# Eight-core audio tower in one launch: rounding on VectorE by a maximum, every low part on GpSimd

**Profiler page.** How to read it: one execution, slowest core, us unless ns; L and a number is a source line. 1 busy time by engine, 2 the same in 40 slices (tenths; PEclk the granted TensorE clock), 3 DMA queues, 4 the chain that set the end, 5 groups by cost and what they waited for, 6 DMA issues and landing times.

```text
span 308.6 us, 6819 instructions; the slowest of 8 cores (304.6 to 308.6 us)
## 1 busy us (share of the span) xinstructions
PE 286.1 (93%) x2511; PEld 259.3 (84%) x2511; DVE 258.3 (84%) x593; ACT 218.1 (71%) x444; POOL 192.3 (62%) x236
## 2 busy tenths in 40 slices
PE   7799688998999999999998999999999999899990
PEld 3688558698998988998997889899899988699990
DVE  3556997789999999999899999989999863578885
ACT  2446765947897887787878778697787877937440
POOL 7364005978566787766677766667475544257895
PEclk9759776579999999999999999999999999999997
DMA  6823000000000000000000000000000000000003
GB/s 166 254 69 69 2 0 2 0 3 0 2 0 2 0 4 2 0 2 0 2 0 3 0 3 0 3 2 0 3 0 2 1 2 0 2 3 0 2 6 60
DMA packets 6517, 5.19 MB, mean 17 GB/s; under 512 B 4589, under 2 KB 5973, under 8 KB 6485
## 3 DMA queue, kind: packets, MB, share of 16 engines
q1 hardware_dynamic: 5753, 4.19, 5.2%
q10 hardware_dynamic: 732, 0.58, 0.9%
HBM read 3.24 MB, written 0.51 MB: 12 GB/s over the span
## 4 chain that ended last, share of the span: by engine, by line
PE 58%; DVE 21%; issue 8%; POOL 7%; DMA 3%; ACT 2%; ACTq 0%; DVEq 0%; POOLq 0%
PE ps L1066 27%; PE ps L988 7%; PE ps L1081 6%; POOL Fl L1564 5%; DVE fx L1763 4%; DVE Fh L1772 4%; PE ps L1096 4%; DMA xt<-in_x 3%; DVE nmax L1859 2%; PE ps L1019 2%; PE ps L1013 2%; PE ps L985 1%; PE ps L1014 1%; PE ps L1044 1%; PE ps L1184 1%
## 5 line engine op out<-in xcount | busy, mean ns | idle before, releaser
L1564 POOL TENSOR_TENSOR Fl<-fx,Fh 128x496 fp32r<-128x496 f32 x81 | 103.3, 1281 | 62.1 <-DVE Fh L1772 59.0
L1066 PE MATMUL ps<-fkh,Fh 128*124 128x248 f32 x384 | 72.5, 298 | 0.6 <-ACT Fh L1421 0.3
L1763 DVE SCALAR_TENSOR_TENSOR fx<-fg,mix,ps 128x496 f32<-128x496 f32 x96 | 68.8, 720 | 2.0 <-ACT ps L1281 1.9
L1066 PE MATMUL ps<-fkh,Fl 128*124 128x248 f32 x384 | 66.7, 282 | 3.0 <-POOL Fl L1564 3.0
L1281 ACT ACTIVATE ps<-fq,mix 128x496 f32<-128x496 f32 x96 | 65.2, 682 | 1.3 <-DVE fx L1763 1.1
L1066 PE MATMUL ps<-fkl,Fh 128*124 128x248 f32 x384 | 65.8, 281 | 0.0
L1345 ACT ACTIVATE prob<-ps,nmax 124x248 f32<-124x248 f32 x128 | 52.7, 465 | 14.5 <-DVE nmax L1859 14.3
L1066 PEld LDWEIGHTS ps<-fkh,Fh 128*124 128x124 f32 x384 | 54.9, 190 | 3.6 <-issue 1.4
L1066 PEld LDWEIGHTS ps<-fkh,Fl 128*124 128x124 f32 x384 | 53.9, 188 | 4.5 <-POOL Fl L1564 4.5
L1772 DVE CAST Fh<-fx 128x496 fp32r<-128x496 f32 x90 | 55.2, 613 | 0.0
L1066 PEld LDWEIGHTS ps<-fkl,Fh 128*124 128x124 f32 x384 | 54.2, 189 | 0.0
(11 more groups left out here) (261 smaller groups left out, 497.1 us busy)
## 6 DMA issues: line engine op xcount, KB each, us to landing
xt<-in_x SPq DMA_DIRECT2D x3, 224.0 KB, 6.0
late<-in_late SPq DMA_DIRECT2D x1, 644.0 KB, 10.0
oT<-in_wall SPq DMA_DIRECT2D x1, 520.0 KB, 10.7
zs<-zh SPq DMA_DIRECT2D x8, 62.0 KB, 2.1
zs<-zl SPq DMA_DIRECT2D x8, 62.0 KB, 2.1
out_dram<-h_all SPq DMA_DIRECT2D x4, 112.0 KB
wf<-in_wf SPq DMA_DIRECT2D x1, 416.0 KB, 8.6
weights<-in_weights SPq DMA_DIRECT2D x1, 256.0 KB, 6.7
```

What stands on the lines that cost most here:

```text
L1066: mm = pe.matmul(dst, F_[:, u % 2, o, ft, b * N + t * NT:b * N + (t + 1) * NT], k_[:, par, ft, b * N:(b + 1) * N], start=n == 0, stop=n == ...
L1564: gp.tensor_tensor(Fl[:, u % 2, o, ft, :], fx[:, k % 4], Fh[:, u % 2, o, ft, :].bitcast(F32), ALU.subtract).then_inc(lo_ready[True], 1)
L1763: nv.scalar_tensor_tensor(out=fx[:, k % 4], in0=fg[:, (par + shift) % 2, ft, :], scalar=mix[:, 1, ft, head:head + 1], in1=part(n), op0=ALU ...
```

**Starting point.**

| | us |
|---|---|
| median of three runs (lowest, highest) | 308.37 (308.33, 311.05) |
| profiled execution: span of the slowest core, number 4 | 308.6 |
| spans of the eight cores | 304.6 to 308.6 |

**Patch.**

- `high` and `split_k` on VectorE no longer copy: they take a `tensor_reduce` with the maximum over a last axis of one element, which writes the same values in the rounded type.
- GpSimd makes all low parts, tile 2 of each unit too, and the low part of q (`low_q`, in slot 2); one semaphore `lo_ready` counts the low parts.
- The expansions of `mbh` and `mbl` for pair 1 stand in slots 1, 3 and 5 of pair 0, and those for pair p + 2 in slots 7, 9 and 15 of pair p, behind a wait for the last G product of pair p + 1's tasks. Each third of them counts on `mb_ready`, and each G task waits for its third.
- GpSimd's fills stand in slots 3 and 9, its low parts of k in slots 10, 11 and 13; ahead of `low_q` and the fills it waits for its own low parts. VectorE's two late roundings of k go from slots 11 and 12 to 10 and 11.
- Second layernorm: GpSimd computes the negative mean from the sum; VectorE's variance is the bare sum of squares, written to `var2`, and ScalarE's root takes the factor 1/64 and the epsilon as scale and bias (`root`). Two small copies on GpSimd go.

The diff, cut to its core:

```diff
+        FIRST_EXPAND_AT, EXPAND_AT = (1, 3, 5), (T_G3 + 1, T_G3 + 3, NS - 1)
+        LOW_Q, UNIT_Q, UNIT_K, LOW_K2, LOW_K1, LOW_K3 = T_Q3, T_Q3 + 1, T_K3, FEATURES, FEATURES + 1, FEATURES + 3
...
-        ON_POOL = (0, 1, 3, 4, 5)
-        POOL_ALONE = 2
-        def is_on_pool(p, k):
-            return k % TILES in ON_POOL or (p, k) == (0, POOL_ALONE)
-        def lows(p, k, on_pool):
-            share = len(ON_POOL) if on_pool else TILES - len(ON_POOL)
-            moved = int((p, k) >= (0, POOL_ALONE)) * (1 if on_pool else -1)
-            return moved + share * (UNITS * p + k // TILES) + sum((j in ON_POOL) == on_pool for j in range(k % TILES + 1))
+        def lows_taken(p, s):
+            return min(TILES * UNITS * p + tile_stepped(s), ALL_TILES)
...
+                        if q and k in (T_G1, T_G2, T_G3):
+                            pe.wait_ge(mb_ready, 3 * (q - 1) + k - T_G1 + 1)
                         if k == T_G1:
-                            if q:
-                                pe.wait_ge(mb_ready, q)
                             pe.wait_ge(qs_ready, q) if q else pe.wait_ge(rest_free, RESTS_TAKEN[R_QS])
...
+                    def root(at):
+                        nc.scalar.activation(var2[:, at], var2[:, at], ACT.Sqrt, bias=ln_eps[0:NT], scale=1.0 / C
+                                             ).then_inc(std_ready2, 1)
...
-                            act.wait_ge(var2_kept, NP - 1)
-                            done = slice(0, 4 * (NP - 1))
-                            nc.scalar.activation(var2[:, done], var2[:, done], ACT.Sqrt).then_inc(std_ready2, 1)
+                            act.wait_ge(var2_ready, NP - 1)
+                            root(slice(0, 4 * (NP - 1)))
...
-                        if exists and is_on_pool(p, k):
+                        if exists:
                             pool.wait_ge(hi_ready, n + 1)
                             gp.tensor_tensor(Fl[:, u % 2, o, ft, :], fx[:, k % 4], Fh[:, u % 2, o, ft, :].bitcast(F32),
-                                             ALU.subtract).then_inc(lo_ready[True], 1)
+                                             ALU.subtract).then_inc(lo_ready, 1)
...
-                        if third == 2:
-                            ins.then_inc(mb_ready, 1)
+                        ins.then_inc(mb_ready, 1)
...
+                    def low_q(q):
+                        pool.wait_ge(qs_high, q + 1)
+                        gp.tensor_tensor(qs[C:], qa[C:], qs[C:].bitcast(F32), ALU.subtract).then_inc(qs_ready, 1)
+                        pool.wait_ge(qs_ready, q)
+                    def beside(p, s, q, par):
+                        if s == LOW_Q:
+                            pool.wait_ge(lo_ready, lows_taken(p, s))
+                            low_q(q)
+                        if s == UNIT_Q:
+                            pool.wait_ge(lo_ready, lows_taken(p, s))
+                            pool.wait_ge(side_free, task_base(p) + T_Q3 + 1)
+                            fill_unit(2 * q + 1, fq[:, par, 1, :])
+                        if s == UNIT_K:
+                            pool.wait_ge(lo_ready, lows_taken(p, s))
+                            pool.wait_ge(side_free, task_base(p) + T_K3 + 1)
+                            fill_unit(2 * q + 2, kx[:, 2, :])
+                        if s == LOW_K2:
                             low_k(q, par, 1, 0, 1)
+                        if s == LOW_K1:
+                            low_k(q, par, 0, 2, 2)
+                        if s == LOW_K3:
+                            low_k(q, par, 2, 1, 3)
                     def slot(p, par, s, first, last):
                         S = NS * p + s
                         steps(p, s, lambda p, k: low(p, k - 1, par))
-                        if s < 3 and not last:
-                            expand(p + 1, s)
-                        slot_task(p, par, s, first, last, feature, lambda *_: None)
-                        if s == FEATURES + 2 and not last:
-                            low_k(p + 1, 1 - par, 0, 2, 2)
-                        if s == FEATURES + 3 and not last:
-                            low_k(p + 1, 1 - par, 2, 1, 3)
+                        if not last:
+                            beside(p, s, p + 1, 1 - par)
+                        if first and s in FIRST_EXPAND_AT:
+                            expand(p + 1, FIRST_EXPAND_AT.index(s))
+                        if p + 2 < NP and s in EXPAND_AT:
+                            pool.wait_ge(side_ready, task_base(p) + T_G3 + 1)
+                            expand(p + 2, EXPAND_AT.index(s))
                         if not first and s == first_finish(last) + FINISH - 1:
                             center(p - 1)
-                        if not first and s == first_finish(last) + FINISH + 1:
-                            keep_variance(p - 1)
                         if last and s >= NS - 3:
                             scale_z2(s - (NS - 3))
                     def center(q):
+                        pool.wait_ge(hsum_ready, q + 1)
+                        gp.tensor_scalar(mean2[:, tiles(q)], hsum[:], -1.0 / C, None, ALU.mult).then_inc(mean2_ready, 1)
                         pool.wait_ge(mean2_ready, q + 1)
-                        gp.tensor_tensor(hc[:], hn[:], stat2[:, 1, :].unsqueeze(2).broadcast_to([NT, 4, C]),
+                        gp.tensor_tensor(hc[:], hn[:], mean2[:, tiles(q)].unsqueeze(2).broadcast_to([NT, 4, C]),
                                          ALU.add).then_inc(hc_ready, 1)
-                        gp.tensor_copy(mean2[:, tiles(q)], stat2[:, 1, :])
-                    def keep_variance(q):
-                        pool.wait_ge(var2_ready, q + 1)
-                        gp.tensor_copy(var2[:, tiles(q)], stat2[:, 3, :]).then_inc(var2_kept, 1)
...
+                    def rounded(dst, src):
+                        return nv.tensor_reduce(dst, src.unsqueeze(2), AX.X, ALU.max)
                     def mixed(p, k, par):
                         n, exists, shift, u, o, ft = tile_of(p, k)
...
                             dve.wait_ge(part_ready, n + 1)
                             if n >= 4:
-                                dve.wait_ge(lo_ready[is_on_pool(p, k - 4)], lows(p, k - 4, is_on_pool(p, k - 4)))
+                                dve.wait_ge(lo_ready, n - 3)
...
-                            nv.tensor_copy(Fh[:, u % 2, o, ft, :], fx[:, k % 4]).then_inc(hi_ready, 1)
-                    def low(p, k, par):
-                        n, exists, shift, u, o, ft = tile_of(p, k)
-                        if exists and not is_on_pool(p, k):
-                            dve.wait_ge(hi_ready, n + 1)
-                            nv.tensor_tensor(Fl[:, u % 2, o, ft, :], fx[:, k % 4], Fh[:, u % 2, o, ft, :].bitcast(F32),
-                                             ALU.subtract).then_inc(lo_ready[False], 1)
+                            rounded(Fh[:, u % 2, o, ft, :], fx[:, k % 4]).then_inc(hi_ready, 1)
                     def step(p, k, par):
                         mixed(p, k, par)
-                        low(p, k - 2, par)
                         high(p, k - 1, par)
                     def split_k(q, par, n, ft):
-                        nv.tensor_copy(fkh[:, par, ft, :], kx[:, n]).then_inc(kh_ready, 1)
+                        rounded(fkh[:, par, ft, :], kx[:, n]).then_inc(kh_ready, 1)
...
-                        if k == T_Q2:
-                            nv.tensor_tensor(qs[C:], qa[C:], qs[C:].bitcast(F32), ALU.subtract).then_inc(qs_ready, 1)
...
-                            nv.tensor_reduce(stat2[:, 0, :], hn[:], AX.X, ALU.add).then_inc(hsum_ready, 1)
-                            dve.wait_ge(hsum_ready, q + 1)
-                            nv.tensor_scalar(stat2[:, 1, :], stat2[:, 0, :], -1.0 / C, None, ALU.mult
-                                             ).then_inc(mean2_ready, 1)
+                            nv.tensor_reduce(hsum[:], hn[:], AX.X, ALU.add).then_inc(hsum_ready, 1)
                     def variance(q):
                         dve.wait_ge(hsq_ready, q + 1)
-                        nv.tensor_reduce(stat2[:, 2, :], hn[:], AX.X, ALU.add).then_inc(hssq_ready, 1)
-                        dve.wait_ge(hssq_ready, q + 1)
-                        nv.tensor_scalar(stat2[:, 3, :], stat2[:, 2, :], 1.0 / C, LN_EPS, ALU.mult, ALU.add
-                                         ).then_inc(var2_ready, 1)
+                        nv.tensor_reduce(var2[:, tiles(q)], hn[:], AX.X, ALU.add).then_inc(var2_ready, 1)
...
-                        if s == FEATURES + 1 and not last:
+                        if s == FEATURES and not last:
                             dve.wait_ge(tile2_ready[T_K1], p + 2)
                             split_k(p + 1, 1 - par, 0, 2)
-                        if s == FEATURES + 2 and not last:
+                        if s == FEATURES + 1 and not last:
```

(5 more changed lines are left out.)

22 lines of the change are left out of this document (4 added, 18 removed).

**Forecast.** VectorE and TensorE were both taken as near their limit. Gains of 1.3, 2.7 and 1.3 us in pairs 1 to 3, 0 in the first and 0.2 in the epilogue, less 0.5, took 308.6 to 303.6 us; range 301 to 309.

**Outcome.** New time over old: 0.984, so faster.

The changed kernel takes 304.33 us in the median (303.11 to 304.81, four runs), the kernel before 308.35 us beside it. The ratio is 0.984, with a 95% interval of 0.981 to 0.988: faster by 1.6%. The forecast was 303.6 us. Executions in which one half of the chip ran at a lower clock are in the medians of this document and not in its ratios.

The account below looks back on a forecast made before the run.

Parts of the forecast that it names:

- The rounding's price: VectorE's rounding by a maximum over one element: taken as 0.666 us without waiting, against the copy's average of 0.613.
- Rivals B and C: Maximum waits as copies do, about 316 us, chance 0.07; one output per element is dear, 326 us, chance 0.11.
- VectorE's sum: VectorE's busy time in a middle pair: from 51.0 us down to 47.7, against 50.6 for TensorE.
- TensorE's floor: TensorE's time for a middle pair without the losses to other engines: 50.6 us, taken from pair 2.
- Pairs 1 to 3: TensorE's time lost to other engines in these pairs comes back: 1.3, 2.7 and 1.3 us.
- q's low part: Its 1.54 us leaves VectorE in a middle pair; GpSimd gains about 1.3 us for it.
- near 44 us: GpSimd's busy time in a middle pair, up from 37.8 and 36.8 us, of 50.6: tight but fits.
- The tightest place, slot 0: Slot 0 of the next pair: GpSimd ends tile 5's low part before TensorE wants it, slack 0.6 to 1.1 us.
- Rival A: GpSimd becomes the late one: 0.5 to 1 us per pair comes back, 305.3 to 308.5 us, chance 0.21.
- The first pair: TensorE waits 1.7 to 2.5 us in slot 6 for the third expansion, against 1.4 lost before; booked as 0.
- The 0.5 us kept for losses at the boundaries: Taken off the 5.5 us of gains for losses that stay at the boundaries with little slack.
- The epilogue's 0.2 us: The variance's tensor_scalar between two expert choices that TensorE waits for goes: 0.2 us won.

Follow-up runs that it names:

- e2: The kernel before with the maximum over one element in place of VectorE's 99 copies, nothing else: 307.24 us, ratio 0.996.
- e1: The changed kernel with VectorE's 99 roundings as copies again: 312.55 us, ratio 1.012 to the kernel before.
- e3: The changed kernel with tile 2's low parts and q's low part on VectorE again: 303.64 us, ratio 0.983 to the kernel before.
- e9: The kernel before with the maximum for both copies and the changed kernel's statistics, order as before: 306.72 us, ratio 0.990.
- e8: The kernel before with the maximum, the new statistics and the changed kernel's order, low parts and expansions as before: 302.86 us, ratio 0.980.
- e4: The changed kernel with pair 0's second expansion ahead of slot 3's fill and the third at the head of slot 4: 301.09 us, ratio 0.978.
- e6: The changed kernel with four more maxima per pair on VectorE, into a buffer nobody reads: 305.44 us, ratio 0.989 to the kernel before.
- e10: The changed kernel with e3's low parts on VectorE and e4's first-pair order together: 302.92 us, ratio 0.980 to the kernel before.
- e5: The changed kernel with all expansions back in slots 0 to 2 of the pair before their use: 305.32 us, ratio 0.988.
- e11: The changed kernel itself, unaltered, run again beside e12: 305.31 us, ratio 0.985 to the kernel before.
- e12: The same program as e4, run a second time: 301.05 us, ratio 0.972 to the kernel before.

**Why the prediction came out as it did.**

**The total** was forecast 0.7 us below the median. The gain was forecast as 5.0 us; it is 5.2 us in the cores' spans and 4.0 us in the medians. It is right as a total; several of its terms are not, and that they cancel is in part luck.

**The rounding's price.** Taken 0.666 us without waiting; measured 0.662, with 10 ns of spread. Rivals B and C are out. What it is worth was misread: the sum carries it as a loss of 1.85 us a pair, since it compares means. e2 wins about 1 us by this exchange alone, with GpSimd loaded as before. e1 shows that with GpSimd as loaded as it now is, the copies cost about 8 us more (a ratio of 1.012 against 0.984), some 1.5 of them by the clock. The copy's mean under the old load was no price for it under the new one.

The Trainium skill's rule in "VectorE: DVE Perf Modes", "Rules for kernel authors", that a tensor_reduce on the hot path is the slowest operation of VectorE, holds here for the single instruction (662 against 404 ns undisturbed) and not for the kernel (304.3 against 312.6 us).

**VectorE's sum.** 47.7 us forecast, 47.1 and 47.3 measured; TensorE's floor 50.6, measured 50.65. For pair 1 two errors cancel: it began from 49.4 us and not from 51, because the stretch of the earlier trace rows is 1.7 us longer than the pair, and it had no variance to lose, because the first one falls in pair 2. 49.4 - 4.2 + 1.85 gives the 47.1 that was measured, closer than durations that overlap can promise (e3). The terms credited with most of the gain were 4.2 us of low parts. e3 gives them back and the middle pairs don't move. The small statistics instructions and the order of the queues are what e9 and e8 show to have counted; the one was a term of 1.00 us, the other was booked at nothing. **Pairs 1 to 3** were to give 1.3, 2.7 and 1.3 us and gave 1.3, 2.7 and 1.2.

**q's low part.** Its 1.54 us was taken as its own price. Two thirds of a microsecond is its own; the rest was its neighbours'.

**GpSimd** was put near 44 us and has 41.4 and 38.3. It began from 36.5 and 36.7 us, cut at the turns. Pair 2 holds no expansions, since there is no pair 4, and the operations became shorter: an expansion takes 0.41 us, not 0.48. The tightest place, slot 0, holds: TensorE waits there for no low part (2.95 and 2.51 us in slot 0 of pairs 2 and 3). Rival A is out.

**The first pair.** A wait of 1.7 to 2.5 us in slot 6 was forecast and 2.15 measured, with 0.4 more in slot 5; e4 shows the cause to be the order alone. The pair was booked at nothing and gave nothing, and that was luck. The wait was set against the 1.4 us that core 4 lost in slot 4. Against core 4 the pair became 1.3 us longer. The other seven cores had lost another 0.7 to 2.0 us in slot 3, which core 4's rows do not show, and that paid for slots 5 and 6.

**The 0.5 us kept for losses at the boundaries** were not lost.

**The epilogue's 0.2 us** was of the right size and did not arrive. The time from the last turn to the end is 47.9 to 48.2 us before and after. In e9, with the changed kernel's statistics, it is 47.7 to 47.9; in e2, which is e9 without them, 47.9 to 48.2. On core 6 the stretch between two choices around the variance did shrink, from 2.97 to 2.77 us. But then a later choice starts late (VectorE, changed kernel, core 6):

```profile
276.98 0.15 DVE L1704 TENSOR_REDUCE pick<-score 124x1 f32<-124x8 f32 x1
...
277.39 0.75 DVE L1708 SCALAR_TENSOR_TENSOR fg<-late,pick,ps 124x512 f32<-124x512 f32 x1 [0.27 <-DVE pick L1704]
```

Before, it followed at once, and so it does in e2, e3 and e6 to e10. The pause of 0.27 or 0.28 us stands in the changed kernel, e1, e4, e5, e11 and e12. The releaser named had been done for 0.27 us, so it was another, which the trace doesn't show. What it was stays open.

**Spans and medians.** The sum was made against the 308.6 us of a core that had lost 4 us in its prologue and won 1.4 back in pair 0. It also set that span beside a median of times, which are 1.8 to 1.9 us longer than the slowest core's span; that 308.6 and 308.35 lie together is chance. The forecast is near all the same, because the gain was taken off from that height.

**What to carry to other kernels.**

An operation that can be held up by a neighbour engine is priced by its longest wait and by what is queued behind it, not by its mean; a form without the wait may be worth a duration half again as long. Below an engine's full load its busy sum says little: look in the slot that is long for the one small instruction that stands ahead of the one somebody waits for. When work is moved ahead across iterations, lay out the first iteration by hand, because there it has no earlier one to hide in.

**What the runs showed of the hardware.**

A copy on VectorE waited through four GpSimd operations in a row, 4.63 us instead of 0.40 (e1). The Trainium skill, "SBUF — State Buffer", section "SBUF: two separate sides", describes the shared ports as a lock that is held for a whole instruction; the trace shows that a queue of GpSimd instructions can hold VectorE off for longer than one.

A maximum over groups of one element costs what the row maximum of 2 groups does: 662 and 668 ns for 496 elements.

A stall cost more than itself on some cores. Busy time by stretch of e1, first pair (the sixth number after the stretch's length, counts in brackets aside, is the granted clock), on the slowest core and then on core 6:

```profile
78.00:80.00 2.00, 0.46 (x5) 0.26 (x3) 2.00 (x4) 1.50 (x5) 1.99 (x4) 1.00 0.00 0
80.00:82.00 2.00, 1.01 (x6) 1.01 (x7) 0.36 (x2) 0.52 (x1) 2.00 (x3) 0.84 0.00 0
82.00:84.00 2.00, 2.00 (x12) 2.00 (x12) 1.78 (x4) 0.00 (x0) 0.48 (x2) 0.50 0.03 8
84.00:86.00 2.00, 2.00 (x14) 1.96 (x14) 1.46 (x3) 1.36 (x3) 1.38 (x2) 0.81 0.00 0
```

```profile
79.14 0.19 PEld L1011 LDWEIGHTS ps<-qs,mbh 128*128 128x128 f32 x1 [2.74 <-POOL mbl L840]
...
81.00:83.00 2.00, 2.00 (x19) 1.92 (x17) 2.00 (x5) 1.63 (x4) 1.27 (x1) 1.00 0.00 0
```

After a wait of 2.72 us the granted clock of the slowest core fell to 0.50, which is the lower of the two levels, 1.2 GHz, and TensorE did 12 matmuls in 2 us. In the changed kernel, after 2.15 us in the same slot, it stayed at 1.00, and TensorE did 19 at 80 to 82 us. Slot 6 takes 6.68 us in e1 and 5.17 in the changed kernel: 0.57 us of the difference is the longer wait, the rest the slower work behind it. But core 6 of e1 waited 2.74 us and kept its clock (slot 6: 5.75 us), and core 2 of e6 waited 2.14 us and fell to 0.55. So the length of this wait alone does not tell whether the clock falls; what else decides stays open.
